# Attention maxima subtracted by TensorE in PSUM instead of by VectorE on the way to SBUF

**Profiler page.** The page is one execution under the profiler, slowest core; times in us unless marked ns, Lnnn a source line. Parts: engine busy times, 40 slices in busy tenths (PEclk is TensorE's granted clock), DMA queues, the critical chain, the costliest instruction groups (busy, mean ns, idle before and its releaser), DMA issues.

```text
span 138.8 us, 3208 instructions; the slowest of 8 cores (136.6 to 138.8 us)
## 1 busy us (share of the span) xinstructions
PE 119.6 (86%) x1151; PEld 84.1 (61%) x1151; DVE 90.8 (65%) x274; ACT 68.7 (50%) x190; POOL 74.9 (54%) x107
## 2 busy tenths in 40 slices
PE   6089999999999689999995999999995989779930
PEld 1067644687556578878762768755771448669920
DVE  0035786774562895586867795567858868997673
ACT  3012424373443867978733838254682424557710
POOL 8201780309999878567699999000002331548633
PEclk9999999999999999999999999999999599999998
DMA  3999999999999998000000000000000000000001
GB/s 77 184 313 310 324 277 261 260 251 183 165 172 222 276 315 308 17 5 0 0 5 0 2 5 0 0 2 5 0 0 0 5 0 0 0 0 0 7 0 38
DMA packets 3343, 13.85 MB, mean 100 GB/s; under 512 B 504, under 2 KB 896, under 8 KB 2432
## 3 DMA queue, kind: packets, MB, share of 16 engines
q1 hardware_dynamic: 1744, 8.16, 18.6%
q0 software_dynamic: 1008, 3.67, 15.9%
q10 hardware_dynamic: 576, 1.81, 4.4%
HBM read 17.19 MB, written 0.13 MB: 125 GB/s over the span
## 4 chain that ended last, share of the span: by engine, by line
PE 62%; DVE 18%; DMA 5%; issue 5%; ACT 4%; POOL 3%; POOLq 1%; DVEq 0%; ACTq 0%
PE bank_a L369 10%; DMA head<-in_head 5%; PE bank_a L470 4%; PE bank_b L484 4%; PE bank_x L362 4%; PE bank_b L470 4%; PE bank_c L359 3%; PE bank_a L359 3%; PE bank_x L364 3%; PE bank_x L363 3%; PE bank_x L359 2%; PE bank_a L396 2%; POOL h L1154 2%; PE bank_x L369 2%; DVE ys L966 2%
## 5 line engine op out<-in xcount | busy, mean ns | idle before, releaser
L1139 POOL TENSOR_TENSOR wmix<-wmix 128x512 f16<-128x512 f32 x28 | 31.6, 1164 | 9.7 <-DMA wmix<-in_wmix 9.7
L1154 POOL TENSOR_TENSOR h<-h 128x256 f16<-128x256 f32 x40 | 26.8, 692 | 17.1 <-ACT h L771 10.1
L369 PE MATMUL bank_a<-idle 128*128 128x512 f16 x95 | 31.1, 415 | 1.2 <-DVE idle L1113 1.2
L362 PE MATMUL bank_x<-wmix,h 128*128 128x128 f16 x96 | 18.4, 219 | 3.3 <-POOL h L1154 1.9
L364 PE MATMUL bank_x<-wmix,h 128*128 128x128 f16 x96 | 18.4, 219 | 0.0
L363 PE MATMUL bank_x<-wmix,h 128*128 128x128 f16 x96 | 18.4, 219 | 0.0
L1148 POOL TENSOR_TENSOR rstd<-ve,half 128x1 f32<-128x1 f32 x8 | 4.6, 571 | 24.2 <-DVE ve L804 24.1
L369 PEld LDWEIGHTS bank_a<-idle 128*128 128x128 f16 x95 | 10.1, 113 | 8.0 <-issue 3.0
L362 PEld LDWEIGHTS bank_x<-wmix,h 128*128 128x128 f16 x96 | 9.3, 97 | 7.2 <-issue 4.3
L666 ACT ACTIVATE probs<-probs 128x512 f32<-128x512 f32 x12 | 7.2, 626 | 6.6 <-DVE probs L890 6.6
L747 ACT ACTIVATE h<-bank_b,head 128x256 f16<-128x256 f32 x16 | 7.6, 476 | 4.4 <-PE bank_b L364 3.9
(11 more groups left out here) (214 smaller groups left out, 290.7 us busy)
## 6 DMA issues: line engine op xcount, KB each, us to landing
wmix<-in_wmix SPq DMA_DIRECT2D x7, 1024.0 KB, 17.2
wmix<-in_wmix POOLq DMA_DIRECT2D x7, 512.0 KB, 23.6
watt<-in_watt ACTq DMA_DIRECT2D x1, 900.0 KB, 16.9
watt<-in_watt ACTq DMA_DIRECT2D x1, 584.0 KB, 11.2
head<-in_head SPq DMA_DIRECT2D x1, 287.5 KB, 6.7
watt<-in_watt ACTq DMA_DIRECT2D x1, 256.0 KB, 6.9
watt<-in_watt SPq DMA_DIRECT2D x1, 256.0 KB, 9.7
cs<-in_ctx SPq DMA_DIRECT2D x1, 128.0 KB, 6.7
```

Of the source, the lines that this page charges most:

```text
L362: mm(out, left(0), right(0), start=first, stop=False, skip_group_check=check)
L369: mm(banks[x][i][:], idle[:, 0:P], idle[:], start=True, stop=True)
L1139: g.tensor_tensor(wmix[:, 1, at], wmix32[:, at], wmix[:, 0, at], ALU.subtract).then_inc(*wmix_lo.done(n))
L1154: g.tensor_tensor(h16[:, n % HIDDEN, 1], h32[:, n % HIDDEN], h16[:, n % HIDDEN, 0], ALU.subtract).then_inc(*lo_by_pool.done(c))
```

**Timings so far.**

- time, median of 3: 140.69 us
- the profiled execution: 140.86 us, its span on the slowest core 138.8 us
- spans of the 8 cores: 136.6 to 138.8 us, granted clocks 0.973 to 0.993
- busy, share of the span: TensorE 86%, VectorE 65%, ScalarE 50%, GpSimd 54%
- chain that ended last: PE 62%, DVE 18%, DMA 5%, issue 5%, ACT 4%, POOL 3%
- matmuls on the zeroed tile (L369): 95, 31.1 us busy, 9.7% of the chain

**Task.**

```python
# m0: L0_xattn, queries from x, keys and values from ctx_1024
# m1: L1_attn, self attention in x;  m2: L1_xattn, plus the query and two layer norms
scores = jnp.einsum('bnlh,bnph->bnlp', qm, km) / np.sqrt(HEAD_DIM)
attn = jax.nn.softmax(scores, axis=-1)
out = jnp.einsum('bnlp,bnph->bnlh', attn, vm)

x = _layernorm(x + L0_attn(x))         # one head
x = _layernorm(x + L0_xattn(x, ctx))   # m0
x = _layernorm(x + L0_ffn(x))          # one-head attention, then 8 experts (mixture 0)
x = _layernorm(x + L1_attn(x))         # m1
x = _layernorm(x + L1_xattn(x, ctx))   # m2
x = _layernorm(x + L1_ffn(x))          # top 2 of 8 experts (mixture 1)
```

**Modification.** The row maximum is stored negated. Its upper 16 bits, read in place, are one bf16 part; VectorE computes the remainder as a second bf16 part, 128x8. TensorE adds both to the scores in their bank with two matmuls of a bf16 identity, each 128x512, their moving operand the 8 maxima broadcast over 64 keys. The exponential reads PSUM and writes `probs`. The four `keep_clock("s")` matmuls are gone, TensorE's steps of the two tiles are interleaved anew, and each tile has one copy to `pt` by ScalarE and one by VectorE. GpSimd makes the bf16 identity once.

```diff
-         "zT": (1, 1), "m2.w": (0, 4), "x6T": (1, 1), "y": (3, 3), "s": (4, 0), "att0": (0, 0), "m2.y": (5, 0), "lb": (6, 0)}
+         "zT": (1, 1), "m2.w": (0, 4), "x6T": (1, 1), "y": (3, 3), "att0": (0, 0), "m2.y": (5, 0), "lb": (6, 0)}
...
-    heads = {m: [f"m{m}.xT"] + [f"m{m}.q"] * q_by_scalar(m, i) + [f"m{m}.p0"] + ([f"m{m}.p1", f"m{m}.pt0"] if i else [f"m{m}.pt0", f"m{m}.p1"]) + [f"m{m}.pt1"] * pt1_by_scalar(m, i)
-             + [f"m{m}.oT"] for m in range(3)}
+    heads = {m: [f"m{m}.xT"] + [f"m{m}.q"] * q_by_scalar(m, i) + [f"m{m}.p0", f"m{m}.p1", f"m{m}.pt{i}", f"m{m}.oT"] for m in range(3)}
...
+        ident16 = sb("ident16", [P, P], BF16)
...
+        mx_lo = sb("mx_lo", [P, TILES, 2, HEADS // 2], BF16)
...
+        def mx_hi(i, hb):
+
+            return mx[:, i, hb].bitcast(BF16).rearrange("p (h two) -> p two h", two=2)[:, 1]
...
+                def lowered(hb):
+
+                    pe.wait_ge(*dve_did[i].after(f"m{m}.mx{hb}"))
+                    mm(banks["ab"[hb]][i][:], ident16[:], mx_hi(i, hb).unsqueeze(2).broadcast_to([P, HEADS // 2, SEQ]),
+                       start=False, stop=False, skip_group_check=True)
+                    pe.wait_ge(*dve_did[i].after(f"m{m}.lo{hb}"))
+                    mm(banks["ab"[hb]][i][:], ident16[:], mx_lo[:, i, hb].unsqueeze(2).broadcast_to([P, HEADS // 2, SEQ]),
+                       start=False, stop=True, skip_group_check=True).then_inc(*pe_did[i].done(f"m{m}.sc{hb}"))
+
+                if i:
+                    yield
                 for g in range(GROUPS):
                     for b in range(PAIR):
                         at = slice(b * SEQ, (b + 1) * SEQ)
                         out = at_bank("ab"[g // 2], i, g % 2 * 256, 256)[at]
-                        last = mm(out, qz[:, i, g, at], kbd[m][:, i, :, at], start=m > 0, stop=m > 0 or g % 2 == 1, skip_group_check=m == 0)
+                        last = mm(out, qz[:, i, g, at], kbd[m][:, i, :, at], start=m > 0 and g % 2 == 0, stop=False, skip_group_check=True)
                     if g % 2:
                         last.then_inc(*pe_did[i].done(f"m{m}.s{g // 2}"))
-                yield
+                        if i:
+                            yield
+                if i == 0:
+                    yield
+                    lowered(0)
+                    yield
+                    lowered(1)
+                    yield
                 def transposed(hb):
                     pe.wait_ge(*act_did[i].after(f"m{m}.p{hb}"))
                     for j in range(4):
@@ -478,7 +496,7 @@
                     last.then_inc(*pe_did[i].done(f"m{m}.pT{hb}"))
 
                 def attend(hb):
-                    pe.wait_ge(*(dve_did if hb and not pt1_by_scalar(m, i) else act_did)[i].after(f"m{m}.pt{hb}"))
+                    pe.wait_ge(*(act_did if hb == i else dve_did)[i].after(f"m{m}.pt{hb}"))
                     for j in range(4):
                         for b in range(PAIR):
                             last = mm(at_bank("b", i, (4 * hb + j) * 2 * VW, 2 * VW)[64 * b:64 * b + 64], pt[:, i, hb, j * P + b * SEQ:j * P + (b + 1) * SEQ],
@@ -488,17 +506,18 @@
                         keep_clock(f"m{m}.o", i)
 
 
+                if i:
+                    lowered(0)
+                    yield
+                    lowered(1)
                 transposed(0)
+                yield
+                transposed(1)
                 if i == 0:
-
-                    keep_clock("s", i, "x")
                     for j in range(TILES):
                         with_bias(at_bank("x", j, 2 * P), f"m{m}o")
                         if m < 2:
                             mm(at_bank("x", j, 2 * P), xT[:, j], kc[:, K_ID:K_ID + P], start=False, stop=False)
-                else:
-                    yield
-                transposed(1)
                 yield
                 attend(0)
                 keep_clock("att0", i, "c")
...
                 def exp(hb):
-                    act.wait_ge(*dve_did[i].after(f"m{m}.sc{hb}"))
-                    go(probs[:, i, hb], probs[:, i, hb], ACT.Exp, scale=MHA_SCALE).then_inc(*act_did[i].done(f"m{m}.p{hb}"))
+                    act.wait_ge(*pe_did[i].after(f"m{m}.sc{hb}"))
+                    go(probs[:, i, hb], banks["ab"[hb]][i][:], ACT.Exp, scale=MHA_SCALE).then_inc(*act_did[i].done(f"m{m}.p{hb}"))
 
 
                 exp(0)
+                exp(1)
                 if i:
-                    exp(1)
                     yield
-                act.wait_ge(*pe_did[i].after(f"m{m}.pT0"))
-                go(pt[:, i, 0], banks["c"][i][:], ACT.Copy).then_inc(*act_did[i].done(f"m{m}.pt0"))
+                act.wait_ge(*pe_did[i].after(f"m{m}.pT{i}"))
+                go(pt[:, i, i], banks["ca"[i]][i][:], ACT.Copy).then_inc(*act_did[i].done(f"m{m}.pt{i}"))
+                if m == 2 and i == TILES - 1:
+                    nc.scalar.preload_act_table_set("gelu_and_others")
+                yield
                 if i == 0:
-                    exp(1)
-                yield
-                if pt1_by_scalar(m, i):
-                    act.wait_ge(*pe_did[i].after(f"m{m}.pT1"))
-                    go(pt[:, i, 1], banks["a"][i][:], ACT.Copy).then_inc(*act_did[i].done(f"m{m}.pt1"))
-                    if m == 2 and i == TILES - 1:
-                        nc.scalar.preload_act_table_set("gelu_and_others")
-                    yield
-                if m == 2 and i == 0:
                     yield
                 if m < 2:
...
                 for hb in range(2):
                     dve.wait_ge(*pe_did[i].after(f"m{m}.s{hb}"))
-                    v.reduce_max(mx[:, i, hb], scores(i, hb), AX).then_inc(*dve_did[i].done(f"m{m}.mx{hb}"))
+                    v.reduce_max(mx[:, i, hb], scores(i, hb), AX, negate=True).then_inc(*dve_did[i].done(f"m{m}.mx{hb}"))
                     dve.wait_ge(*dve_did[i].after(f"m{m}.mx{hb}"))
-                    tt(probs[:, i, hb].rearrange("p (h k) -> p h k", k=SEQ), scores(i, hb),
-                       mx[:, i, hb].unsqueeze(2).broadcast_to([P, HEADS // 2, SEQ]), ALU.subtract).then_inc(*dve_did[i].done(f"m{m}.sc{hb}"))
-                yield
-                if not pt1_by_scalar(m, i):
-                    dve.wait_ge(*pe_did[i].after(f"m{m}.pT1"))
-                    v.tensor_copy(pt[:, i, 1], banks["a"][i][:]).then_inc(*dve_did[i].done(f"m{m}.pt1"))
-                if i or m < 2:
-                    yield
+                    tt(mx_lo[:, i, hb], mx[:, i, hb], mx_hi(i, hb), ALU.subtract).then_inc(*dve_did[i].done(f"m{m}.lo{hb}"))
+                yield
+                dve.wait_ge(*pe_did[i].after(f"m{m}.pT{1 - i}"))
+                v.tensor_copy(pt[:, i, 1 - i], banks["ac"[i]][i][:]).then_inc(*dve_did[i].done(f"m{m}.pt{1 - i}"))
+                yield
                 dve.wait_ge(*pe_did[i].after(f"m{m}.o"))
...
             pool.wait_ge(head_in, 16)
+            g.tensor_copy(ident16[:], kc[:, K_ID:K_ID + P]).then_inc(filled, 1)
```

More of the change, by code:

```diff
@@ L125, in tensor_steps @@
     first = ["x0T", "qk0", "v0", "ctxT", "s0", "kctx", "pT0", "o0", "v2ctx"]
-    heads = {m: [f"m{m}.xT", f"m{m}.q", f"m{m}.s0", f"m{m}.s1", f"m{m}.pT0", f"m{m}.pT1", f"m{m}.o", f"m{m}.oT", f"m{m}.w"]
+    heads = {m: [f"m{m}.xT", f"m{m}.q", f"m{m}.s0", f"m{m}.s1", f"m{m}.sc0", f"m{m}.sc1", f"m{m}.pT0", f"m{m}.pT1", f"m{m}.o", f"m{m}.oT", f"m{m}.w"]
              for m in range(3)}
@@ L136, in q_by_scalar @@
     return m == 1 or i == 1
-def pt1_by_scalar(m, i):
-    return m == 2 or i == 0
 def scalar_steps(i):
     first = ["x0T", "ctxT", "p0", "k2", "pT0"]
-    heads = {m: [f"m{m}.xT"] + [f"m{m}.q"] * q_by_scalar(m, i) + [f"m{m}.p0"] + ([f"m{m}.p1", f"m{m}.pt0"] if i else [f"m{m}.pt0", f"m{m}.p1"]) + [f"m{m}.pt1"] * pt1_by_scalar(m, i)
-             + [f"m{m}.oT"] for m in range(3)}
+    heads = {m: [f"m{m}.xT"] + [f"m{m}.q"] * q_by_scalar(m, i) + [f"m{m}.p0", f"m{m}.p1", f"m{m}.pt{i}", f"m{m}.oT"] for m in range(3)}
     norm = {n: [f"{n}.ln", f"{n}.rstd"] for n in ("l0", "l1", "l2", "l3")}
@@ L159, in vector_steps @@
     heads = {m: [f"m{m}.q"] * (not q_by_scalar(m, i)) + ["m1.kbd", "m1.v"] * (m == 1) + ["m2.qt"] * (m == 2)
-             + [f"m{m}.mx0", f"m{m}.sc0", f"m{m}.mx1", f"m{m}.sc1"] + [f"m{m}.pt1"] * (not pt1_by_scalar(m, i))
+             + [f"m{m}.mx0", f"m{m}.lo0", f"m{m}.mx1", f"m{m}.lo1"] + [f"m{m}.pt{1 - i}"]
              + [f"m{m}.den", f"m{m}.o"] + ["m2.oq"] * (m == 2) for m in range(3)}
@@ L528, in before_mixture0 @@
                 yield from single(i, 0)
-                pe.wait_ge(filled, 3)
+                pe.wait_ge(filled, 4)
                 pe.wait_ge(watt_in[2], 16)
```

**Effect.** Slower: a run takes 6.7% more time than it did.

The changed kernel takes 150.2 us, the median of 4 runs (149.93 to 150.58), beside 140.76 us for the kernel before on the same chip. The ratio is 1.0665, with a 95% interval of 1.0626 to 1.0705: 9.4 us were lost, where 1.8 us were forecast.

The account below looks back on a forecast made before the run. The prediction took TensorE to bound the attentions. Its terms, 0.6 + 0.6 + 0.3 us for the three attentions and 0.3 us for the remainder, summed to 1.8 us more, hence 142.4 us, range 141.0 to 143.6 us.

Parts of the forecast that it names:

- That TensorE would bound the changed attention: In the attentions: the stage is wholly bound by TensorE, with nothing left of VectorE's saving of 4 x 0.69 us each.
- The size of that work: TensorE per attention: additions 1.72 us less filler 0.86 us, so 0.86 us more; about 0.6 us in each of the first two.
- 0.3 us of stalls: In the attention stage before the change: about 0.3 us of stalls that could absorb part of TensorE's added 0.86 us.
- The tiny remainder beside GpSimd: Second attention: the maximum's 128x8 remainder stands between two matmuls while GpSimd splits weights, 0.3 us more.
- The end of the third attention: Third attention: the chain leaves by tile 0's denominator, ahead of tile 1's last products, so only 0.3 us is lost.
- The strongest other side: Attentions: VectorE's chain sets the pace, last exponential some 0.6 us earlier each, kernel 138.9 us; chance of faster 0.13.

**Why the prediction was wrong.**

**The cause.** The kernel lost 9.4 us (140.76 to 150.2 us) for two reasons, which together are all of it: with both undone it took 140.98 us, a ratio of 0.9961 (0.9916 to 1.0006) to the kernel before on the same chip. The first is the eight matmuls that TensorE does per attention to add the maxima. They, and in the second attention a small operation on VectorE that they wait for, lengthened the three attentions by 1.44, 2.29 and 1.17 us, 4.9 us together. The second has nothing to do with maxima: on VectorE tile 0 now gives up one turn more than tile 1 in the third attention, so tile 1 is served first after it, and the stretch up to mixture 1 grew from 10.95 to 14.83 us, with 0.43 us more between it and mixture 1's first matmul. With that turn alone put right the stretch took 11.02 us, and the kernel 145.55 us.

**That TensorE would bound the changed attention: right.** The forecast said that VectorE's saved subtractions would bring nothing, since TensorE gets more work. When TensorE did eight matmuls on a zeroed tile in place of the additions, with no data in common and VectorE still subtracting, the attentions took 8.92, 8.85 and 8.48 us, against 9.00, 9.78 and 8.55 us in the changed kernel. The work alone nearly reproduces the first and the third.

**The size of that work: wrong, and this step failed for the attentions.** The prediction priced the eight additions at 8 x 0.215 = 1.72 us, took off 0.86 us for the four filler matmuls that the change removes, and let 0.3 us of stalls, for which it gave no row, absorb part of the rest: 0.6 us for each of the first two attentions. The 0.86 us held; the other two terms did not. The additions cost 2.24 us, since a matmul between groups of another kind costs more than in a row of its like. Two of them between groups of scores lengthened that stream by 0.69 us (4.99 us for four groups with two pairs between them, 3.60 us without), and two ahead of transposes took 0.43 us: 2 x 0.69 + 2 x 0.43 us. And in the first two attentions there was no stall to absorb anything. With the idle matmuls in place, TensorE's stretch from the first score to the last value product grew from 9.44 to 10.82 us and from 9.50 to 10.88 us, by 1.38 us = 2.24 - 0.86. The third grew from 9.33 to 10.43 us; the 0.28 us less are waits that it did have before. (The sum 140.69 + 1.8 is also 142.5 and not 142.4, which changes nothing.)

**The tiny remainder beside GpSimd: the mechanism right, the size too small.** The prediction gave 0.3 us to the 128x8 operation in the second attention. It took 0.17 us in the first attention and 0.48 to 1.12 us in the second, where GpSimd was splitting weights. With it and its matmul left out the second attention became 1.64 us shorter, the first only 0.86 us, so it cost 0.8 us beyond its matmul; against the run with idle matmuls the excess is 0.93 us. With the scores of both tiles computed first, it was hidden (9.78 to 8.76 us). The first attention shows it too, where GpSimd happens to reach into it: with the turn put right, one core took 9.79 us there, and its first remainder 1.04 us, beside 9.00 us and 0.17 us on five of the others.

The Trainium skill, page "SBUF — State Buffer", section "SBUF: two separate sides", says that VectorE and GpSimd share one pair of ports as an exclusive lock, and that a VectorE operation with two SBUF inputs needs it too when GpSimd reads SBUF. The remainder reads the maximum twice from SBUF, and the split takes 1.16 us a piece; an operation that grows from 0.17 to at most 1.12 us agrees with waiting for the end of one split. No run here changed the operands to show the port itself.

**The end of the third attention: missed, and this step failed for the rest of the loss.** The prediction put nothing down for what follows the third attention, and gave that attention a discount, 0.3 us instead of 0.6, because the chain left it by tile 0's denominators, ahead of tile 1. It cost 1.17 us. That lead was no property of the data but of two yields, of which the diff removed one's condition; VectorE's turns were not counted. Because each engine works through both tiles in a fixed order, a single extra turn made tile 0's norm start 1.75 us after its denominators instead of 0.94, and left VectorE idle for 2.24 us waiting for tile 1's Gelu, in the last 1.40 us of which tile 0's was ready. From there both tiles come up to mixture 1 together instead of one after the other: 3.9 us in the stretch and 0.4 us behind it.

**The strongest other side: did not happen.** It held that VectorE's chain set the pace, so that saving on it would make the kernel faster. Half of it is true while VectorE subtracts: with the filler gone, TensorE stood still for about 0.7 us in the first and in the second attention, and these were only 0.18 and 0.11 us shorter than before (7.38 us each). But 0.7 us is all there was to fill before TensorE took over, and the additions brought 2.24 us.

**What to carry to other kernels.**

Before work is moved to an engine, measure its spare time where the work goes, not its busy share. Filler matmuls count as busy and hide slack: taking 0.86 us of them out, in a new order of the steps, made an attention at most 0.18 us shorter as long as VectorE set the pace, but counted in full once TensorE did. Price a short matmul between two groups by the whole sequence, its own time and what it adds to the groups on both sides of it. And where engines walk several tiles in lockstep by turns, count the turns of every tile on every engine after an edit: here one surplus turn cost 4.3 us, nearly as much as the additions in all three attentions (4.9 us).

**What the runs showed of the hardware.**

- At a granted clock of 1.00, eight f32 score matmuls (weights 128x64, 256 columns) took 0.86 us between groups of their own kind, 0.91 us as the first behind an f16 matmul, 0.96 us as the last ahead of f32 transposes, and 1.01 us between two matmuls or pairs of 512 columns in f16 or bf16. The pair ahead of such a group took 0.54 us, not 0.43. It made no difference whether the additions were real (bf16, waiting for VectorE) or idle (f16, waiting for nothing).
- A 128x8 subtraction on VectorE with both inputs in SBUF took 0.17 us alone and up to 1.15 us where it overlapped a GpSimd operation, mostly 0.48 us or about 1.1 us, in the changed kernel and with the turn put right.
- ScalarE's exponential of 128x512 took 0.60 us from PSUM and 0.63 us from SBUF, so the place of its source brought next to nothing.
- The length of an attention repeated to 0.02 us over eight cores in every run, but for the first attention of the changed kernel (9.00 to 9.37 us) and of the run with the turn put right (9.00 to 9.79 us). The stretch with mixture 0 varied from 46.4 to 48.8 us at a granted clock of 1.00, and took 49.5 to 50.9 us on the five cores where the clock fell in it. Stage lengths told causes apart that the total time could not.
